# Scores of two heads interleaved on two row strips and two PSUM banks

### What is the reference?

```python
q = layer_norm(dwconv3x3(q, w_pool_q), g_q, b_q)     # k and v the same way
attn = einsum('bqc,bkc->bqk', qf * scale, kf)        # 12 heads, 256 x 256, depth 16
attn = attn + rel_h[:, :, :, :, None] + rel_w[:, :, :, None, :]
attn = softmax(attn)
o = attn @ vf + ori_q
return o @ w_proj.T + b_proj
```

### Which lines change?

Six pairs of heads take the place of the twelve heads in the scores. Within a pair the matmuls alternate between the two heads, that is between two row strips and two banks. The pair p + 1 is issued ahead of the transposes of head 2p. The banks of the scores, of the row factors and of the last group of four heads are new, some waits move with them, and three calls of `keep_warm` (heads 3 to 9 had four, at 3, 5, 7 and 9, and head 10 had none and now has one) fall away on balance.

```diff
--- before.py
+++ after.py
@@ -192,10 +192,12 @@
             return bank[b][:, 0:2 * n].rearrange("p (a n) -> p a n", a=2)
 
         TILE_BANK = [1, 2, 3, 4, 5]
-        SCORE_BANK, PT_BANK, O0_BANK, ROW_BANK = [3, 4, 5], [6, 7], [1, 2, 0], 5
+        SCORE_BANK, PT_BANK, O0_BANK = [3, 4, 5], [6, 7], [1, 2, 1]
+        HEAD_BANK = [3, 4, 3, 2, 4, 0, 3, 5, 4, 0, 3, 5]
         PROJ_BANK = [3, 4]
         U_BANK, V_BANK = [6, 0, 7], 2
-        QSEL, KSEL = [bank[b][:, h * TOK:(h + 1) * TOK] for b, h in ((1, 0), (0, 1), (0, 1))], [bank[b][:, 0:TOK] for b in (3, 0, 0)]
+        QSEL, KSEL = [bank[b][:, h * TOK:(h + 1) * TOK] for b, h in ((1, 0), (0, 1), (2, 1))], [bank[b][:, 0:TOK] for b in (3, 0, 2)]
+        ROW_PLACE = [bank[b][:, h * TOK:(h + 1) * TOK] for b, h in ((1, 1), (2, 1), (5, 0))]
         V1_BANK, O1_BANK, OUT_BANK = 5, [0, 1, 2, 3], [4, 5]
         RCOR_BANK = 2
         LAST_BANK = 1
@@ -482,7 +484,7 @@
 
             def sum_rows(g):
                 act.wait_ge(S["rrow_ps"], g + 1)
-                act.activation(rrow[g], halves(ROW_BANK, TOK)[:, g % 2, :], ACT.Copy).then_inc(S["rrow_done"], 1)
+                act.activation(rrow[g], ROW_PLACE[g], ACT.Copy).then_inc(S["rrow_done"], 1)
 
             for h in range(HEADS0):
                 probabilities0(h, 0)
@@ -735,7 +737,7 @@
                 if h >= 2:
                     dve.wait_ge(S["p_done"], TT * (h - 1))
                 for it in range(TT):
-                    dve.tensor_tensor_reduce(out=nscore[:, h % 2, it, :], in0=halves(SCORE_BANK[h % 2], TOK)[:, it, :],
+                    dve.tensor_tensor_reduce(out=nscore[:, h % 2, it, :], in0=halves(HEAD_BANK[h], TOK)[:, it, :],
                                              in1=bias0[:, h % 2, it, :], scale=-1.0, scalar=3.0e38, op0=ALU.add, op1=ALU.min,
                                              accum_out=nmax0[:, h, it:it + 1]).then_inc(S["nscore_done"], 1)
 
@@ -1047,20 +1049,26 @@
                 select(t, nrm[2], KSEL[t], "ksel_ps")
 
 
-            def score0(h):
-                t, r = h // 4, slice(32 * (h % 4), 32 * (h % 4 + 1))
+            def score_pair(p):
+                t = p // 2
                 pe.wait_ge(S["qparts_done"], t + 1)
                 pe.wait_ge(S["klo_done"], t + 1)
-                if h == 1:
+                if p == 0:
                     pe.wait_ge(S["nrm_done"], 4)
-                if h >= 2:
-                    pe.wait_ge(S["nscore_done"], TT * (h - 1))
-                for it in range(TT):
-                    q = qparts[t][r, it * 128:(it + 1) * 128]
-                    dst = halves(SCORE_BANK[h % 2], TOK)[:, it, :]
-                    mm(dst, q, khigh[t][r, :], start=True, stop=False)
-                    last = mm(dst, q, klow[t][r, :], start=False, stop=True)
-                last.then_inc(S["score_done"], 1)
+                else:
+                    pe.wait_ge(S["nscore_done"], TT * (0, 1, 2, 3, 6, 8)[p])
+                if p == 1:
+                    pe.wait_ge(S["vlo_done"], 2 * TT)
+                if p == 3:
+                    pe.wait_ge(S["nrm_done"], 5)
+                for it in range(TT):
+                    for keys in (khigh, klow):
+                        for h in (2 * p, 2 * p + 1):
+                            r = slice(32 * (h % 4), 32 * (h % 4 + 1))
+                            last = mm(halves(HEAD_BANK[h], TOK)[:, it, :], qparts[t][r, it * 128:(it + 1) * 128], keys[t][r, :],
+                                      start=(keys is khigh), stop=(keys is klow))
+                            if it == TT - 1 and keys is klow:
+                                last.then_inc(S["score_done"], 1)
 
             def transpose0(h):
                 if h < 2:
@@ -1068,7 +1076,7 @@
                     pe.wait_ge(S["u_dve"], h + 1)
                 else:
                     pe.wait_ge(S["pT_done"], h - 1)
-                if h < 3 or h % 2:
+                if h < 3 or h > 9:
                     keep_warm(1, ident, cst0[:, 0:TOK], PT_BANK[h % 2])
                 pe.wait_ge(S["p_done"], TT * (h + 1))
                 for it in range(TT):
@@ -1078,8 +1086,11 @@
 
             def values0(h):
                 pe.wait_ge(S["pThi_done"], h + 1)
-                if h == 0:
-                    pe.wait_ge(S["vlo_done"], 2 * TT)
+                if h == 4:
+                    pe.wait_ge(S["qparts_done"], 3)
+                    pe.wait_ge(S["klo_done"], 3)
+                if h == 8:
+                    pe.wait_ge(S["on_done"], 1)
                 g = h // 4
                 for part in range(2):
                     if part:
@@ -1092,12 +1103,8 @@
 
             def sum_rows(g):
                 pe.wait_ge(S["rrep_done"], 2 * (g + 1))
-                if g == 0:
-                    pe.wait_ge(S["nrm_done"], 5)
-                if g == 2:
-                    pe.wait_ge(S["rrow_done"], 1)
-                for it in range(TT):
-                    last = tr(halves(ROW_BANK, TOK)[:, g % 2, it * 128:(it + 1) * 128], rrep[:, it, 0:128], ident)
+                for it in range(TT):
+                    last = tr(ROW_PLACE[g][:, it * 128:(it + 1) * 128], rrep[:, it, 0:128], ident)
                 last.then_inc(S["rrow_ps"], 1)
 
             def project_out(g):
@@ -1113,7 +1120,7 @@
             pe.wait_ge(S["u_act"], 1)
             keep_warm(2, ident, cst0[:, 0:TOK], 6)
             centred(4)
-            score0(0)
+            score_pair(0)
             variance(4, 4)
 
             pe.wait_ge(S["v_done"], 1)
@@ -1122,8 +1129,8 @@
                 last = tr(bank[V_BANK][:, it * CH + 128:(it + 1) * CH], q1v1[64:128, it * 128:(it + 1) * 128], ident[64:128, 64:128])
             last.then_inc(S["vT_done"], 1)
             for h in range(HEADS0):
-                if h + 1 < HEADS0:
-                    score0(h + 1)
+                if h % 2 == 0 and h + 2 < HEADS0:
+                    score_pair(h // 2 + 1)
                 if h >= 2:
                     values0(h - 2)
                 if h == 4:
```

### Where does the old version spend its time?

How to read it: one execution, slowest core, us unless ns; L and a number is a source line. 1 busy time by engine, 2 the same in 40 slices (tenths; PEclk the granted TensorE clock), 3 DMA queues, 4 the chain that set the end, 5 groups by cost and what they waited for, 6 DMA issues and landing times.

```text
span 166.8 us, 2896 instructions
## 1 busy us (share of the span) xinstructions
PE 157.2 (94%) x995; PEld 136.0 (81%) x995; DVE 116.1 (70%) x291; ACT 92.1 (55%) x217; POOL 89.0 (53%) x113
## 2 busy tenths in 40 slices
PE   7699999999999978997999999998999999999992
PEld 5378476578787766885998897998899999999992
DVE  0638699698979846596587635385499797976752
ACT  3123607689696882590898635286256675653500
POOL 8499964578386502991556493008926448091000
PEclk9999999999999999999999999999999999999999
DMA  5950042216600000630000270026528748500001
GB/s 157 309 183 0 2 141 62 75 56 154 273 4 0 0 0 0 190 147 0 0 2 4 41 290 0 4 49 284 189 46 285 194 156 271 182 13 0 4 0 47
DMA packets 6404, 15.91 MB, mean 95 GB/s; under 512 B 1358, under 2 KB 3702, under 8 KB 6390
## 3 DMA queue, kind: packets, MB, share of 16 engines
q1 hardware_dynamic: 6102, 15.27, 28.8%
q10 hardware_dynamic: 288, 0.45, 0.8%
HBM read 14.72 MB, written 0.96 MB: 94 GB/s over the span
## 4 chain that ended last, share of the span: by engine, by line
PE 80%; POOL 8%; DMA 3%; DVE 3%; ACT 2%; issue 2%; ACTq 0%; POOLq 0%; DVEq 0%
PE bank L1310 18%; PE bank L1334 11%; PE bank L1335 5%; PE bank L1000 5%; PE bank L968 5%; PE bank L1088 4%; PE bank L1197 4%; POOL wsplit L348 4%; DMA cols<-in_cols 3%; PE bank L1061 3%; PE bank L1076 3%; PE bank L1230 2%; PE bank L1204 2%; POOL tapw L305 2%; PE bank L1024 2%; POOL wsplit L376 2%
## 5 line engine op out<-in xcount | busy, mean ns | idle before, releaser
L348 POOL TENSOR_TENSOR wsplit<-wraw,wsplit 128x768 fp32r<-128x768 f32 (+2 forms) x18 | 35.3, 1983 | 37.0 <-ACT wsplit L423 16.9
L1310 PE MATMUL bank<-xparts,wsplit 128*128 128x256 f32 x240 | 31.0, 285 | 1.0 <-issue 0.9
L1310 PEld LDWEIGHTS bank<-xparts,wsplit 128*128 128x128 f32 x240 | 29.4, 191 | 1.7 <-ACT wsplit L423 1.2
L1334 PE MATMUL bank<-wsplit,parts 128*128 128x384 f32 x96 | 27.7, 358 | 0.0
L423 ACT ACTIVATE wsplit<-wraw 128x1536 fp32r<-128x1536 f32 (+1 forms) x16 | 21.1, 1329 | 9.9 <-PE bank L1335 7.4
L335 POOL TENSOR_TENSOR attn<-relt 128x256 f32<-128x256 f32 x24 | 18.8, 807 | 11.2 <-DVE nmax L738 7.5
L1335 PE MATMUL bank<-wsplit,parts 128*128 128x192 f32 x96 | 24.0, 250 | 0.0
L597 ACT ACTIVATE parts<-bank 128x512 fp32r<-128x512 f32 x24 | 14.3, 598 | 13.6 <-PE bank L1310 13.4
L1335 PEld LDWEIGHTS bank<-wsplit,parts 128*128 128x128 f32 x96 | 18.3, 191 | 0.0
L891 DVE SCALAR_TENSOR_TENSOR parts<-bank,parts 128x512 fp32r<-128x512 f32 x24 | 15.5, 681 | 4.0 <-ACT parts L597 4.0
L1334 PEld LDWEIGHTS bank<-wsplit,parts 128*128 128x128 f32 x96 | 18.1, 188 | 0.0
(11 more groups left out here) (191 smaller groups left out, 304.4 us busy)
## 6 DMA issues: line engine op xcount, KB each, us to landing
wraw<-in_wexp SPq DMA_DIRECT2D x8, 768.0 KB, 4.7
wraw<-in_wexp SPq DMA_DIRECT2D x8, 576.0 KB, 4.8
cst<-in_cst SPq DMA_DIRECT2D x1, 544.0 KB, 7.1
rel_products<-ubuf SPq DMA_DIRECT2D x2, 248.0 KB, 2.0
wqkv<-in_wqkv SPq DMA_DIRECT2D x1, 432.0 KB, 5.5
cst<-in_cst ACTq DMA_DIRECT2D x1, 376.5 KB, 4.3
w1cat<-in_w1cat SPq DMA_DIRECT2D x1, 336.0 KB, 6.3
wqkv<-in_wp SPq DMA_DIRECT2D x3, 96.0 KB
```

The costliest lines, as they stand in the source:

```text
L348: pool.tensor_tensor(w[:, 1, a:b], wraw[0:p, e % 2, a:b], w[:, 0, a:b].bitcast(fp32), ALU.subtract).then_inc(S[done], 1)
L1310: last = mm(halves(UP_BANK[u % 4], TOK)[:, i, :], wt, x[:, :], start=(n == 0), stop=(n == len(terms) - 1))
L1334: mm(y, h_hi[:, e % 2, hh, t], w[:, :, c], start=(hh == 0), stop=False)
```

### What were the times without the change?

| | |
|---|---|
| time, median of 3 runs | 168.52 us (168.41 to 168.76) |
| time of the profiled execution | 168.67 us |
| its span | 166.8 us |
| TensorE busy | 157.2 us, 94% |
| VectorE busy | 116.1 us, 70% |
| ScalarE busy | 92.1 us, 55% |
| GpSimd busy | 89.0 us, 53% |
| first scores of the first attention start | 30.8 us |
| last scores of it start | 55.1 us |

### What did the forecast say?

TensorE carries the chain of waits in the first attention and sheds some 4.3 us, but nearly full VectorE can give only about 2 us. So 168.5 - 2.0 = 166.5 us, range 165.2 to 168.1.

### Did it help?

Slower: a run takes 2.4% more time than it did.

| | before | after |
|---|---|---|
| time, median | 168.64 us (4 runs, 168.41 to 170.58) | 173.19 us (4 runs, 171.87 to 173.69) |
| ratio to before | | 1.0238 (1.0184 to 1.0292) |
| time of the profiled execution | 168.67 us | 172.70 us |
| its span | 166.8 us | 170.9 us |
| TensorE busy | 157.2 us | 155.7 us |

The change made the kernel slower. (Ratios leave out executions more than 1.5% above the fastest of their kernel; such are only four of the ten of the last experiment.) From the start of that weight split to the end of the span the two profiles are alike (166.8 - 65.56 = 101.2 us, 170.9 - 69.56 = 101.3 us). So all of the 4.0 us lies ahead of it: 1.3 ahead of the first scores and 2.7 in the first attention.

The account below looks back on a forecast made before the run.

Parts of the forecast that it names:

- TensorE would lose some 4.3 us of work: First attention's twelve heads: 1.3 us from three keep-warm calls, 3 us from paired scores with a good part of overlap.
- The forecast's way to a slower kernel: Score pairs: each strip change costs 0.31 us, a pair 2.5 instead of 1.34, time about 174 us; slower given 0.09.
- a delay of 1 to 1.5 us at the start would be largely recovered: Second pair waits for values' low parts, head 0's transposes behind it; 1 to 1.5 us, recovered by heads 1 and 3.
- VectorE's spare time would cap the gain at 2 us: First attention: VectorE keeps all its work, with 0.5 us to give in each of two stretches and 1 us between.
- the keep-warm calls are worth 1.3 us: First attention on TensorE: removing three keep-warm calls of 0.43 us each saves 1.3 us.

Follow-up runs that it names:

- the last experiment: The kernel before the change, with only its keep-warm calls altered to heads 0, 1, 2, 10 and 11: 169.75 us median of 10, ratio 0.997.

### Why was the prediction wrong?

The forecast was 166.5 us from 168.5, faster, with a range to 168.1. The kernel measured 173.19 us, a ratio of 1.0238, and 172.48 in a second set, 1.0149. The main cause: TensorE works in order, and the second pair of scores, which has to wait 1.64 us, stands ahead of the transposes that feed ScalarE and VectorE. With the transposes of head 0 put ahead of it, 2.6 of the 3.3 us of that second set came back (by the medians 172.48, 169.84, and 169.15 before). Some 0.8 to 1.2 us of this belong to TensorE's clock, which fell near that wait and, with the transposes first, in nine of ten executions did not.

**That TensorE would lose some 4.3 us of work** was right, if a little low. A pair of heads takes 0.75 us in the chain of waits, where two heads took 1.34; six pairs give 3.5 us, and three keep-warm calls 1.3, 4.8 together. The Trainium skill, "TensorE: Matmul & The Clock Gate", Part 3, says that matmuls on different row groups run concurrently; here the trace agrees, with two starts every 0.12 us in place of one. The forecast's way to a slower kernel, that a change of strip costs 0.31 us each time, did not come about.

**That a delay of 1 to 1.5 us at the start would be largely recovered** is the step that failed, in its size and above all in the recovery. The second pair waits for the low parts of the values, because head 3's scores use the bank from which VectorE makes them. The wait was seen (1.64 us), but not what stands behind it on TensorE's in-order queue. The transposes of head 0 came at 37.7 us in place of 34.1; 1.3 us of that lie ahead of the first scores, so the delay was 2.2 us. ScalarE idled 2.8 us and VectorE 1.9, and these are the engines that had no time to give: in the stretch from 36 to 44 us VectorE's busy time fell from 7.47 to 4.37 us, and with the transposes of head 0 first it was 6.95. Work of theirs that is put off cannot be made up when it sets the pace. With the transposes of head 0 put ahead of that pair, and nothing else, the kernel took 169.84 us, a ratio of 1.003 (0.9986 to 1.0075) to before, where the unedited change took 172.48 on the same chip.

**The clock** did not come into the forecast's sum at all. In both profiles of the change the granted clock fell to 0.50, that is 1.2 GHz, near the idle stretch of 1.64 us: in one 0.6 us after its end, for 3.4 us, in the other 0.2 us after its start, for 6.8 us. The warm calls and transposes of heads 0 and 1 took about twice their time. With the idle stretch filled by four keep-warm calls the profiled execution stayed at 1.00, and its stage from the first scores to the weight split was 0.8 to 1.2 us shorter, not the 1.7 that half of 3.4 us is: part of it turned into a longer wait for VectorE. The transposes put first brought about 1.2 us more.

What makes the clock fall is not settled. Its mean was 0.969 to 0.987 in all eight executions of the change, 0.987 to 0.99 in five of ten with the wait filled, 0.99 in one of ten with the transposes first, and never below 0.997 in 25 of the kernel before. So filling this one wait about halves how often it falls and does not stop it. Idle stretches of up to 1.45 us in the profiles of these kernels left it at 1.00, while in the kernel before with three keep-warm calls less it once fell with TensorE busy for 12.96 of the 13 us before. The Trainium skill, "TensorE: Matmul & The Clock Gate", Part 1, describes two states, 1.2 and 2.4 GHz, set by how busy the engine has been; the levels 0.50 and 1.00 here agree, and that last fall does not look like it.

**That VectorE's spare time would cap the gain at 2 us** took for granted that the saved time of TensorE can be used. It became waiting: 5.3 us in five lines of waits in the heads that the kernel before does not have (its own one, 1.0 us behind the last heads, is in both). Scores issued in pairs need their bank and their operands a head earlier, and each wait holds the values and transposes behind it: 0.9 us for the normalisation that frees bank 5, 0.6 (1.15 with the transposes first) for the low queries of heads 4 to 7. These waits are there also in the kernel that is level with before, and with the next point they are the likely reason why it is not faster; no run took them away.

**GpSimd's memset** was not thought of. It waits for the last scores, which now are issued two heads earlier, and so it runs beside VectorE's copies of the row factors. These ended after 2.26 us, 0.94 before, and held TensorE 1.4 us; VectorE's next operations started at their usual pace but also ended only with the memset. All four profiles of kernels with the pairs have this, at 2.25 or 2.26 us, whether the clock fell or not; the two profiles of kernels with the scores head by head have not (0.94). The Trainium skill, "GPSIMD Engine Reference", section 1, says that GpSimd shares its interfaces to SBUF with VectorE, and that they contend when VectorE runs an instruction in a two-port mode or with two inputs in SBUF. That the copies end with the memset would fit; in which mode they ran no trace shows, and no run took the memset away, so this 1.3 us is read from traces and not shown by an experiment.

**That the keep-warm calls are worth 1.3 us** can't be confirmed: with them alone taken from the kernel before, the ratio is 0.997 (0.9915 to 1.0024) over six of ten executions, and the mean of all ten is 170.27 us against 169.33. Five of the ten had a mean clock of 0.95 to 0.98, so that the missing calls make falls of the clock more frequent is not excluded. In each of the three profiles with a fall, the first one came ahead of the first call that is missing, in heads 0 to 2, which have the same calls as before.

About 1.3 us of the profiled difference lies ahead of the scores, in code that did not change, and was absent in two of four profiles of kernels with the pairs. It widens the measured ratio (1.0149 and 1.0238 in two sets) and is no part of the cause. What stays open: how fast the pairs are with all their waits removed, whether the memset moved behind the copies gives its 1.3 us, and what part the keep-warm calls that were taken away have in the clock; none of these was tried with the pairs.

### What carries over to other kernels?

Work saved on the engine that looks full is worth nothing if the new order puts a wait in front of the work that feeds the next engines. When instructions are moved ahead, list every wait that moves with them, take the time at which each is met from the trace, and look at what is queued behind it, above all the steps that release nearly full engines. Then look at the clock in every execution and not in one profile alone, and ask which work on other engines the earlier signal sets free.

### What did the runs show of the hardware?

- Matmuls of 32 rows and 256 columns, alternating between two row strips and two banks, start two in 0.12 us, weights included; on one strip it is one.
- The granted clock fell to 0.50 for 3.4 us from 36.6 us, 0.6 us after an idle stretch of 1.64 us; in a second execution it fell 0.2 us after the start of that stretch, for 6.8 us. Idle stretches of 0.6 to 1.45 us in three profiles left it at 1.00. In one execution of another kernel it fell for 10.3 us with TensorE busy for 12.96 of the 13 us before.
- Two copies of 128 x 128 on VectorE took 0.36 us beside an idle GpSimd, 0.94 beside its additions, and 2.26 beside additions and then a memset of 128 x 1536, with whose end they ended. The next operation started 0.87 us after the copies in that case too, but it and the one after ended with the memset as well (1.39 us for 0.41). Beside the additions alone, operations of VectorE with an input in PSUM (0.41 us for 128 x 256) kept their time.
